# Gelu remainders of two slices per job made on Pool instead of VectorE

### What is the reference?

```python
# layer 0: queries from x, keys and values from the context
y = layer_norm(hidden_states, ln1_w, ln1_b)
out = softmax(q(y) @ k(ctx) * scale) @ v(ctx)        # 16 heads of 16
hidden = out @ cproj_w + cproj_b + residual
y = layer_norm(hidden, ln2_w, ln2_b)
y = gelu(y @ fc_w + fc_b, approximate=True)          # 256 -> 1024
return hidden + y @ proj_w + proj_b                  # 1024 -> 256
# layer 1: queries from the output of layer 0 (the latents),
# keys and values from [context, latents], rmsnorm before the MLP
out = gelu(rmsnorm(attn_out) @ mlp_w1 + mlp_b1) @ mlp_w2 + mlp_b2
return out + residual
```

### What does the change do?

For slices 0 and 1 of jobs 0 to 6, VectorE still makes `hid_hi`, and Pool makes `hid_lo`. Pool's fourteen remainders count on a semaphore of their own, and TensorE and ScalarE wait for the one that belongs to the slice. On Pool the two stand in iteration j (for the MLP of job j-1) after `stack_latents` and before `hidden_rstd`.

```diff
+        def on_pool(n):
+            return n % SLICES < 2 and n // SLICES < JOBS - 1
+
+        def wait_hid_split(eng, n):
+            if on_pool(n):
+                eng.wait_ge(hid_split_pool, sum(on_pool(k) for k in range(n + 1)))
+            else:
+                eng.wait_ge(hid_split, sum(not on_pool(k) for k in range(n + 1)))
...
             def mlp_down(j, i):
-                pe.wait_ge(hid_split, SLICES * j + i + 1)
+                wait_hid_split(pe, SLICES * j + i)
...
                 if n >= 2:
-                    act.wait_ge(hid_split, n - 1)
+                    wait_hid_split(act, n - 2)
...
                 nc.vector.tensor_copy(hid_hi[:, i % 2], gelu_raw[:, i % 2]).then_inc(hid_hi_done, 1)
+                if on_pool(n):
+                    return
                 dve.wait_ge(hid_hi_done, n + 1)
...
+            def gelu_lo(j, i):
+                pool.wait_ge(hid_hi_done, SLICES * j + i + 1)
+                nc.gpsimd.tensor_tensor(hid_lo[:, i % 2], gelu_raw[:, i % 2], hid_hi[:, i % 2].bitcast(F32),
+                                        ALU.subtract).then_inc(hid_split_pool, 1)
...
                 if j + 1 < JOBS and layer(j + 1) == 1:
                     stack_latents(j + 1)
+                if j > 0:
+                    gelu_lo(j - 1, 0)
+                    gelu_lo(j - 1, 1)
                 if j == PAIRS + 1:
                     weights_lo(LAST_PROJ, len(CHUNK_SLOT))
                 hidden_rstd(j)
```

More of the change, by code:

```diff
@@ L238, in xattn_kernel @@
         gelu_done, hid_hi_done, hid_split, hid_used = sem("gelu_done"), sem("hid_hi_done"), sem("hid_split"), sem("hid_used")
+        hid_split_pool = sem("hid_split_pool")
         stored = sem("stored")
```

### Where does the old version spend its time?

The page is one execution under the profiler, slowest core; times in us unless marked ns, Lnnn a source line. Parts: engine busy times, 40 slices in busy tenths (PEclk is TensorE's granted clock), DMA queues, the critical chain, the costliest instruction groups (busy, mean ns, idle before and its releaser), DMA issues.

```text
span 348.8 us, 7002 instructions
## 1 busy us (share of the span) xinstructions
PE 288.7 (83%) x2640; PEld 258.2 (74%) x2640; DVE 236.4 (68%) x441; ACT 177.3 (51%) x339; POOL 111.3 (32%) x135
## 2 busy tenths in 40 slices
PE   0172956596999799999999999939999999999685
PEld 0072834594999599989986998618998699868684
DVE  5798596648657856775893569973589358853732
ACT  3249342416347835753847458624484843484220
POOL 7513030333017703631350434644335042220200
PEclk9996785858899989999999999967999999999999
DMA  5346038302481376149122821323702183010000
GB/s 188 138 151 181 4 92 214 83 8 55 114 225 35 86 159 212 50 114 220 48 47 49 215 60 32 86 69 82 191 2 56 42 224 79 1 33 2 0 33 30
DMA packets 18433, 32.34 MB, mean 93 GB/s; under 512 B 4824, under 2 KB 7520, under 8 KB 18400
## 3 DMA queue, kind: packets, MB, share of 16 engines
q1 hardware_dynamic: 16672, 29.14, 31.8%
q0 software_dynamic: 1728, 2.76, 3.0%
HBM read 10.19 MB, written 1.05 MB: 32 GB/s over the span
## 4 chain that ended last, share of the span: by engine, by line
PE 60%; DVE 23%; issue 9%; ACT 3%; DMA 2%; SPq 1%; POOL 1%; ACTq 0%; DVEq 0%; POOLq 0%
PE bank L396 26%; PE mlp_bank L396 9%; PE o_bank L520 7%; DVE neg_max L936 7%; PE bank L486 6%; PE bank L506 5%; PE bank L433 3%; PE bank L545 3%; DVE x_norm L886 3%; DVE k_lo L922 2%; DVE q_hi L912 2%; DVE hid_hi L1008 2%; DVE w_lo L860 1%; DVE q_lo L915 1%; DVE o_raw L950 1%
## 5 line engine op out<-in xcount | busy, mean ns | idle before, releaser
L936 DVE TENSOR_REDUCE neg_max<-bank 128x2 f32<-128x512 f32 (+1 forms) x96 | 60.5, 683 | 16.3 <-PE bank L486 15.8
L762 ACT ACTIVATE gelu_raw<-bank,vec 128x256 f32<-128x256 f32 x64 | 26.8, 470 | 70.0 <-PE bank L396 70.0
L520 PE MATMUL o_bank<-probs,v_ones 128*32 128x128 f32 x768 | 36.9, 306 | 15.9 <-DVE o_raw L950 14.5
L486 PE MATMUL bank<-k_stack,q_stack 97*128 97x128 f32 (+1 forms) x256 | 39.8, 304 | 8.4 <-DMA k_stack<-mask_bias 7.8
L748 ACT ACTIVATE probs<-bank 128x512 f32<-128x512 f32 x64 | 34.7, 607 | 17.7 <-PE bank L506 17.4
L486 PEld LDWEIGHTS bank<-k_stack,q_stack 97*128 97x128 f32 x256 | 36.0, 213 | 9.4 <-DVE q_stack L1039 8.0
L506 PE MATMUL bank<-q_stack,k_stack 98*128 98x256 f32 x192 | 38.5, 314 | 1.8 <-DVE k_lo L922 1.0
L396 PE MATMUL mlp_bank<-w_hi,hid_hi 128*128 128x256 f32 x128 | 37.6, 294 | 2.3 <-DVE hid_lo L1010 2.3
L396 PE MATMUL bank<-y_hi,w_hi 128*128 128x256 f32 x128 | 38.0, 297 | 1.4 <-DVE y_lo L900 1.4
L520 PEld LDWEIGHTS o_bank<-probs,v_ones 128*32 128x32 f32 x768 | 19.5, 117 | 26.4 <-issue 16.3
L396 PE MATMUL bank<-y_lo,w_hi 128*128 128x256 f32 x128 | 36.5, 286 | 0.0
(11 more groups left out here) (115 smaller groups left out, 745.3 us busy)
## 6 DMA issues: line engine op xcount, KB each, us to landing
q_stack<-q_hi SPq DMA_DIRECT2D x56, 128.0 KB, 3.4
w_raw<-weights SPq DMA_DIRECT2D x24, 256.0 KB, 3.6
k_stack<-k_hi SPq DMA_DIRECT2D x72, 64.0 KB, 2.3
q_stack<-q_lo SPq DMA_DIRECT2D x28, 128.0 KB, 3.5
ctx_raw<-ctxT SPq DMA_DIRECT2D x8, 256.0 KB, 2.7
k_stack<-k_lo SPq DMA_DIRECT2D x32, 64.0 KB
x_sb<-x SPq DMA_DIRECT2D x4, 256.0 KB, 3.0
k_stack<-k_hi POOLq DMA_DIRECT2D x16, 64.0 KB, 3.0
```

The costliest lines, as they stand in the source:

```text
L486: mm = pe.matmul(bank[:, at:at + n * P], q_stack[rows_, p, e, c, cols], k_stack[rows_, slots, p, c, cols], start=True, stop=True)
L520: mm = pe.matmul(o_bank[32 * h:32 * h + 32, quad * P:quad * P + P], v_ones[:, b, s, 4 * quad + h, :], probs[:, slot, h * P:h * P + P], sta ...
L762: nc.scalar.activation(gelu_raw[:, i % 2, f, :], bank[:, f * T:f * T + T], ACT.Gelu_apprx_tanh, bias=col(layer(j), V_FCB, 2 * i + f)).then ...
L936: nc.vector.tensor_reduce(neg_max[:, b, first:first + 2 * heads - 1:2], bank[:].rearrange("p (h n) -> p h n", h=heads), AX.X, ALU.max, neg ...
```

### How long did it take before?

| What | Value |
|---|---|
| Median of 3 runs | 350.59 us (350.38 to 353.27) |
| Span of the profiled execution | 348.8 us |
| TensorE busy (matmuls) | 288.7 us, 83% |
| VectorE busy | 236.4 us, 68% |
| ScalarE busy | 177.3 us, 51% |
| Pool busy | 111.3 us, 32% |
| Chain that ended last | PE 60%, DVE 23%, issue 9%, ACT 3%, POOL 1% |

### Did it help?

Slower: a run takes 1.0% more time than it did.

| Kernel | Median | Runs | Ratio to the kernel before (95% interval) |
|---|---|---|---|
| before, beside it | 350.49 us | 4 (350.19 to 353.27) | |
| changed | 354.56 us | 4 (353.80 to 356.34) | 1.0103 (1.0059 to 1.0148) |
| before, timed again later | 351.09 us | 19 (346.79 to 352.57) | |
| changed, timed again later | 354.30 us | 10 (350.87 to 356.23) | 1.0081 (1.0033 to 1.0128) |

The kernel is slower, by 4.1 us in the first timing and 3.2 us in the second. The ratios leave out disturbed runs, so they need not be the quotients of the medians. The runs of one kernel lie up to 7 us apart. In the profiled executions, which lie closer together, the differences arise mostly in the first 100 us and go with the granted clock of TensorE.

A forecast was written before the change was run, and what follows sets the result against it. TensorE was taken to bound the stretches where the change acts; near-zero gain and costs of 1.2 + 0.6 + 1.0 = 2.8 us, counted as 2.4, gave 353.0 us, 8 times in 10 between 350.6 and 355.6.

The forecast's parts named there:

- The gain is near zero: After attention: fourteen subtractions of 0.69 us, 9.7 us, leave VectorE, but almost none of it is on the path.
- 0.6 us in each of the first two jobs: First products of jobs 0 and 1: Pool's subtraction takes 0.6 us more, so each starts some 0.6 us later; 1.2 us.
- 0.6 us over jobs 2 to 5, behind the transfers: Jobs 2 to 5: Pool first issues eight transfers, so the remainder ends 0.3 us late in one job; 0.6 us estimated overall.
- About 1 us, because Pool's remainders hold back the copy of the heads in the last iteration: Last iteration: two Pool remainders until about 311.2 would overlap the o_raw copy TensorE waits for; about 1 us lost.
- The strongest way to the other side: VectorE, freed of 0.69 us before casts, head copies and oT_lo, lets normalisation and oT_lo through earlier; TensorE follows: 349.5 us.
- the part taken off for later waits: Whole kernel: a little of the 2.8 us sum is absorbed by later waits, leaving say 2.4 us.
- the two likelier outcomes: Whole kernel's time: within 1% of the kernel before, chance 0.65, or slower by over 1%, chance 0.32.

### Why was the prediction right, and which terms were off?

**The main cause.** In the MLP of each job, slice 0's remainder stands directly in front of a product that TensorE is ready to run. On Pool it takes 1.29 us in place of 0.69. The trace of the changed kernel shows TensorE waiting 0.6 us for it in each of the first two MLPs, and the execution falls a further 0.22 to 0.36 us behind in each of the next four, where Pool first issues eight transfers (4.1 us). Together that is 2.5 us in the profiled execution. With only slice 0 moved, the same steps appear one for one and the kernel took 353.97 us against 352.00; with only slice 1 moved, no step appears and it took 352.55 against 352.00 (ratio 1.0016, 0.9969 to 1.0063). With nothing moved, but the remainder of slice 0 made twice on VectorE in two jobs, the product waited 0.73 us for it. These waits are 2.5 us of the 4.1 and 3.2 us by which the medians moved; the rest is open.

**"The gain is near zero": right.** The prediction said that the 9.7 us taken from VectorE were hardly on the path. VectorE's busy time fell by only 7.4 us and its share of the chain stayed at 23%: its subtractions fell by 10.1 us (23.0 to 12.9), but its casts of `hid_hi` took 19.8 us in all in place of 17.2, some of them held up beside Pool. Not all fourteen were off the path: in jobs 0 and 1 TensorE's weight load waited 0.24 us for slice 0's remainder already before, so what was added there came on top in full.

**"0.6 us in each of the first two jobs": right,** 0.63 and 0.62 us. The trace before had the clue: the product started 0.06 us after the remainder's end, so there was no room. The matmuls' waits did not list it, but the weight load of this product had waited 0.24 us for the remainder, which became 0.86. The Trainium skill, in "GPSIMD Engine Reference", section "Engine selection", puts Pool at about twice VectorE's time for elementwise work with two inputs; the trace agrees, with 1289 ns against 693 ns, a factor of 1.86.

**"0.6 us over jobs 2 to 5, behind the transfers": right in kind, too small.** It measured 0.22, 0.34, 0.36 and 0.34 us, 1.26 in all. The prediction had put 0.3 us on the job it looked at, which measured 0.34, and let the others off with less. With the two remainders put ahead of the transfers the waits of three of these jobs went away (-0.01, 0.00 and 0.01 us; in the fourth, job 4, a longer stretch at the low clock level covers it), but the kernel took 353.53 us against 352.00 (ratio 1.0104, where the change had 1.0103 and 1.0081): three later stretches then fell behind by 0.38 to 0.57 us each, and in one of them the chain shows the scores waiting for the keys that these transfers stack.

**"About 1 us, because Pool's remainders hold back the copy of the heads in the last iteration": wrong.** The copy (`o_raw`) ran while Pool was at the two remainders, in its usual 0.69 us. The timeline of the changed kernel, VectorE and Pool:

```profile
311.36 2.53 POOL L1127 TENSOR_TENSOR hid_lo<-gelu_raw,hid_hi 128x512 fp32r<-128x512 f32 x2
...
312.60 0.69 DVE L944 COPY o_raw<-o_bank 128x512 f32<-128x512 f32 x1 [2.80 <-PE o_bank L514]
```

The step that failed was to carry over to every VectorE instruction what the trace showed for one kind. `q_lo`, the remainder of the queries, took 10.08 us for two instructions beside Pool's work, but it reads two tensors in SBUF; the copy reads PSUM. `oT_lo`, which reads one tensor in each, was not held up either: two took 0.88 us from 95.75, inside Pool's remainder from 95.45 to 96.75. The cast of slice 1, which reads and writes SBUF, was held up, as these rows of VectorE and Pool show:

```profile
198.66 1.24 DVE L1002 CAST hid_hi<-gelu_raw 128x512 fp32r<-128x512 f32 x1 [0.81 <-ACT gelu_raw L756]
```

```profile
198.32 1.29 POOL L1127 TENSOR_TENSOR hid_lo<-gelu_raw,hid_hi 128x512 fp32r<-128x512 f32 x1
```

It ended at 199.90, 0.29 us after Pool, 1.24 us in place of 0.43. Its product runs more than 4 us later, so this cost nothing. The Trainium skill, in "SBUF — State Buffer", section "SBUF: two separate sides", says that VectorE and GpSimd contend for one pair of ports only, held for a whole instruction, and only where the VectorE instruction reads two SBUF inputs or uses both ports. These rows agree with it, as far as they go: the cast began second and ended just behind Pool's instruction, and the two kinds that read PSUM ran on; that the cast used both ports no view shows. With only job 6's remainders moved the kernel took 351.62 us against 352.00 (ratio 0.9995, 0.9944 to 1.0047), and in the trace nothing grew by more than 0.24 us around this copy, in place of 1.

**The strongest way to the other side, VectorE freed early so that TensorE follows:** not seen. With slice 1 alone moved, VectorE was freed of seven subtractions and no stretch became shorter (0.00 to 0.02 us).

**The sum.** 2.8 us were added up, 2.4 were counted, and 353.0 us was predicted. The waits came to 2.5 us. That this is so near 2.4 is luck: the wrong 1 us of the last iteration was made up by the term behind the transfers, twice as large as thought, and by the part taken off for later waits. The medians moved by 4.1 and 3.2 us, and the ratios, 1.0103 and 1.0081, lie on both sides of the 1% that parted the two likelier outcomes.

What lies above the waits is open. It is not the changed kernel's alone: with the remainder made twice on VectorE, the waits grew by 1.4 us and the median by 2.95. The mean granted clock does not explain it either. The kernels that do not delay the first product (the one before, and those with slice 1 alone or job 6 alone) have 70 runs with a clock on record; 11 had 0.931 or more, and they took 346.79 to 348.73 us, median 348.14. Of 44 runs of the four kernels that delay it, five had 0.932, about as large a share, and they took 350.83 to 351.79 us, median 351.18: 3.0 us more at the most granted clock. The other runs lie 1.9 us apart (medians 352.18 and 354.07). So the kernels with the delay reach the high clock too, and are slower at either. Two of those five were profiled, the one with slice 0 alone moved and the one with the remainders ahead of the transfers. In their traces the shift grew by 3.1 and 3.5 us from 90 us to the end. The stretches with the first product, and in the second kernel the three behind them, make 2.7 and 3.3 us of that, the clock in job 4 included; the rest was not separated.

### What carries over to other kernels?

Before work is moved to a slower engine, look for its consumer's start: where that followed the end of the work by 0.06 us, there was no room, though the matmuls' waits listed none. Read the waits of TensorE's weight loads as well; there it stood with 0.24 us. What the moved work queues behind on its new engine counts too; here it was eight transfer issues. Relieving a busy engine gained nothing here where its work was not on the chain, and the same work one buffer later (slice 1) could be moved for nothing.

### What did the runs show of the hardware?

- The holding up of VectorE by Pool depends on the operands. Beside Pool's subtractions, casts from SBUF to SBUF took 1.10 to 1.24 us in place of 0.43 in the MLPs of jobs 2 to 5; a copy from PSUM took its usual 0.69 and two subtractions of a PSUM and an SBUF operand their usual 0.88. Seen once, in the kernel before: beside eight Pool instructions in a row, from 221.65 to 230.42 us, a subtraction of two SBUF operands took 9.42 us, to 230.98, and the next one 0.74. VectorE waited out the row, not one instruction of it.
- Executions of one unchanged kernel ranged from 346.79 to 353.65 us. In the profiled executions of all the kernels here the shift that arose before 90 us, in code that all kernels share, lay between -2.8 and +2.7 us, and the mean granted clock from 40 to 90 us between 0.67 and 0.77. Differences of 1 to 3 us could be placed only by following the shift through matched instructions.
